# Cross-attention operands of a decoder layer: k's bf16 pieces copied straight into their rows, q's stored once and reloaded in 4 KB runs

**Profile.** One profiled execution on the slowest core, in us unless ns is written; L12 is line 12 of the kernel. 1 busy time (PEld: TensorE's weight loads), 2 busy tenths in 40 slices (PEclk: granted clock), 3 DMA queues, 4 the chain that ended last, 5 costly groups with the idle time before them and its releaser, 6 DMA issues.

```text
span 330.4 us, 10345 instructions
## 1 busy us (share of the span) xinstructions
PE 260.3 (79%) x4101; PEld 167.3 (51%) x4102; DVE 174.3 (53%) x527; ACT 169.8 (51%) x250; POOL 119.1 (36%) x162
## 2 busy tenths in 40 slices
PE   2646459969989989989969989978822499999960
PEld 1434326435745746646635654534411168778750
DVE  1135524426766766766645766523456126676760
ACT  1202027855776777767746877857810125444430
POOL 9025204105027027127116117120032005676673
PEclk9999559989999999999989999979985569999996
DMA  6001999953944945945833953951091223100000
GB/s 188 16 16 31 277 365 313 258 122 97 279 109 161 255 110 182 233 132 176 204 84 120 249 117 137 247 147 34 4 204 22 52 59 80 50 19 31 21 19 7
DMA packets 42707, 43.17 MB, mean 131 GB/s; under 512 B 3345, under 2 KB 38932, under 8 KB 41504
## 3 DMA queue, kind: packets, MB, share of 16 engines
q1 hardware_dynamic: 39520, 38.69, 43.8%
q0 software_dynamic: 1248, 2.14, 2.0%
q10 hardware_dynamic: 1888, 1.64, 2.0%
HBM read 25.52 MB, written 17.39 MB: 130 GB/s over the span
## 4 chain that ended last, share of the span: by engine, by line
PE 36%; issue 18%; DMA 16%; POOL 13%; DVE 7%; SPq 6%; ACT 3%; POOLq 0%; DVEq 0%; ACTq 0%
PE psO L368 9%; PE psS L368 8%; PE psY L368 8%; PE psX L368 7%; POOL out L1301 7%; DMA kst<-k_parts 6%; DMA k_parts<-ksplit 4%; SPq L321 4%; DMA slots<-x2s,slot 2%; POOL slots L780 2%; DMA xTb<-xT 2%; PE psG L1196 1%; SPq L354 1%; DMA oT<-outputs_and_sums 1%; ACT p L533 1%
## 5 line engine op out<-in xcount | busy, mean ns | idle before, releaser
L519 ACT ACTIVATE p<-psS 128x1024 f32<-128x1024 f32 x128 | 127.0, 1025 | 61.5 <-PE psS L368 61.1
L368 PE MATMUL psS<-qst,kst 128*32 128x512 bf16 x1024 | 82.3, 391 | 14.0 <-issue 10.0
L368 PE MATMUL psO<-p,vaug 128*32 128x256 f32 x1024 | 81.8, 389 | 3.1 <-ACT p L519 2.5
L368 PEld LDWEIGHTS psS<-qst,kst 128*32 128x32 bf16 x1024 | 31.2, 99 | 40.1 <-issue 20.0
L368 PEld LDWEIGHTS psO<-p,vaug 128*32 128x32 f32 x1024 | 29.9, 111 | 25.8 <-ACT p L519 12.3
L1301 POOL DMA_INDIRECT out<-y,xs x23 | 23.9, 1038 | 5.1 <-issue 5.1
L780 POOL DMA_INDIRECT slots<-x2s,slot x16 | 16.3, 1020 | 24.7 <-DVE slot L119 20.3
L1166 DVE TENSOR_TENSOR hid<-silu,psU 128x352 f32<-128x352 f32 x23 | 12.0, 522 | 23.1 <-ACT silu L1268 23.1
L1297 POOL TENSOR_TENSOR rstd<-ve,half 128x1 f32<-128x1 f32 x23 | 13.1, 568 | 27.7 <-DVE ve L1183 27.5
L1268 ACT ACTIVATE silu<-psG 128x352 f32<-128x352 f32 x23 | 10.7, 465 | 21.5 <-PE psU L1196 21.5
L771 POOL TENSOR_TENSOR rstd<-ve,half 128x2 f32<-128x2 f32 x8 | 5.6, 706 | 43.5 <-DVE ve L577 43.5
(11 more groups left out here) (150 smaller groups left out, 429.9 us busy)
## 6 DMA issues: line engine op xcount, KB each, us to landing
kst<-k_parts SPq DMA_DIRECT2D x16, 384.0 KB, 5.6
qst<-q_parts SPq DMA_DIRECT2D x16, 256.0 KB, 6.7
outputs_and_sums<-oS SPq DMA_DIRECT2D x7, 512.0 KB
k_parts<-ksplit SPq DMA_DIRECT2D x8, 384.0 KB, 3.3
q_parts<-qsplit SPq DMA_DIRECT2D x16, 192.0 KB, 3.5
gu<-gate_up SPq DMA_DIRECT2D x1, 2816.0 KB, 11.3
ctxb<-ctxT SPq DMA_DIRECT2D x8, 256.0 KB, 3.0
k_parts<-ksplit SPq DMA_DIRECT2D x8, 256.0 KB, 3.9
```

The source lines that it names most:

```text
L368: return nc.tensor.matmul(out_, l, r, start=start, stop=stop, **k)
L519: nc.scalar.activation(p2[:, c % NP2, :], psS[:, c % 2, :], ACT.Exp, scale=SCALE, bias=-CEILING).then_inc(probs_ready, 1)
```

**Old kernel.**

- time, median of 3 runs: 334.17 us (331.83 to 334.36)
- the profiled execution: 332.2 us, span 330.4 us
- PE busy: 260.3 us (79%)
- DVE, ACT, POOL busy: 174.3, 169.8, 119.1 us
- moved by DMA: 43.17 MB in 42707 packets, 38932 of them under 2 KB
- DMA queue of the sync engine: 39520 packets, 38.69 MB, 43.8% of the 16 engines' span
- chain that ended last: PE 36%, issue 18%, DMA 16%, POOL 13%

**Computes.**

```python
x = _layernorm(x + self_attention(x))            # one head of 128
q = (x @ Wq + bq).reshape(B, 256, 16, 8)
k = (ctx @ Wk + bk).reshape(B, 512, 16, 8)
v = (ctx @ Wv + bv).reshape(B, 512, 16, 8)
scores = jnp.einsum('blhe,bshe->bhls', q, k)
A = jax.nn.softmax(scale * scores, axis=-1)
out = jnp.einsum('bhls,bshd->blhd', A, v)        # then Wo, bo
x = _layernorm(x + out)
x = _layernorm(x + expert_of_argmax(x))          # top-1 of 8 experts
```

**Patch.** k's pieces no longer pass through DRAM: eight transfers copy a piece of `ksplit` each, in pieces of 1 KB, straight into 16 rows of `kst`. q's three pieces are stored once (they were stored in 8 slots), and six transfers load them into `qst`, whose layout is turned so that a row of one half is one run of 4 KB. The order in the sync queue is now: q's store, k's copies, q's loads, then the loads of the next context and the next x. GpSimd makes the low pieces of q and the middle and low pieces of k ahead of the scatter of the previous sequence's rows, where the scatter stood between them.

```diff
-Q_SLOTS, K_SLOTS = 8, 5
-K_FROM = (1, 2, 0)
+PIECES_OF_ROWS = ((0, 0), (1, 0), (2, 0), (0, 1), (1, 1), (2, 1), (0, 2), (1, 2))
...
-    qst = sb("qst", [P, 2, U, 2, S], BF16)
+    qst = sb("qst", [P, 2, 2, U, S], BF16)
...
-    qd = nc.dram_tensor("q_parts", [Q_SLOTS, P, S], BF16).ap()
-    kd = nc.dram_tensor("k_parts", [K_SLOTS, P, SC], BF16).ap()
+    qd = nc.dram_tensor("q_parts", [NP, P, S], BF16).ap()
...
             if "k2" in steps:
                 q = 1 - p
+                if i >= 0:
+                    sp.wait_ge(qst_in, QST_IN * (i + 1))
+                sp.wait_ge(qlow_ready, i + 2)
+                sp.dma_start(qd.rearrange("n p s -> p n s"), qsplit[:]).then_inc(qd_in, 16)
+                if i >= 1:
+                    sp.wait_ge(scores_done, CH * i)
+                sp.wait_ge(klow_ready, i + 2)
+                for n, (_, piece) in enumerate(PIECES_OF_ROWS):
+                    sp.dma_start(kst[16 * n:16 * n + 16, q], ksplit[:, piece]).then_inc(kst_in, 16)
+                sp.wait_ge(qd_in, QD_IN * (i + 2))
+                if i == -1:
+                    sp.wait_ge(qst_cleared, 1)
+                for first in range(0, ROWS, NP):
+                    n = min(NP, ROWS - first)
+                    for half in range(2):
+                        sp.dma_start(qst[16 * first + half:16 * (first + n):2, q, half].rearrange("p u s -> p (u s)"),
+                                     qd[0:n].rearrange("n (e h u) s -> h (n e) (u s)", h=2, u=U)[half]).then_inc(qst_in, 16)
                 if i + 2 < B:
                     sp.wait_ge(filled[BANK["v2"]], number("v2", i))
                     load_ctx(i + 2)
-                if i >= 0:
-                    sp.wait_ge(kst_in, KST_IN * (i + 1))
-                sp.wait_ge(klow_ready, i + 2)
-                for first in range(0, K_SLOTS, NP):
-                    n = min(NP, K_SLOTS - first)
-                    sp.dma_start(kd[first:first + n].rearrange("n p s -> p n s"), ksplit[:, 0:n]).then_inc(kd_in, 16)
-                if i >= 0:
-                    sp.wait_ge(qst_in, QST_IN * (i + 1))
-                sp.wait_ge(qlow_ready, i + 2)
-                for first in range(0, Q_SLOTS, NP):
-                    n = min(NP, Q_SLOTS - first)
-                    sp.dma_start(qd[first:first + n].rearrange("n p s -> p n s"), qsplit[:, 0:n]).then_inc(qd_in, 16)
-                sp.wait_ge(kd_in, KD_IN * (i + 2))
-                if i >= 1:
-                    sp.wait_ge(scores_done, CH * i)
-                k_rows = kd.rearrange("n (r u) s -> (n r) (u s)", u=U)
-                for n, first in enumerate(K_FROM):
-                    at, size = 3 * 16 * n, 16 * min(NP, Q_SLOTS - 3 * n)
-                    sp.dma_start(kst[at:at + size, q].rearrange("p u s -> p (u s)"),
-                                 k_rows[16 * first:16 * first + size]).then_inc(kst_in, 16)
                 load_next_x(i)
-                sp.wait_ge(qd_in, QD_IN * (i + 2))
-                if i == -1:
-                    sp.wait_ge(qst_cleared, 1)
-                for half in range(2):
-                    sp.dma_start(qst[half:P:2, q, :, half, :],
-                                 qd.rearrange("n (e h u) s -> h (n e) (u s)", h=2, u=U)[half]).then_inc(qst_in, 16)
...
-                              kst[:, p, u, kt * P + 32 * n:kt * P + 32 * n + 32], qst[:, p, u], tile_position=(0, 32 * n))
+                              kst[:, p, u, kt * P + 32 * n:kt * P + 32 * n + 32], qst[:, p, :, u, :], tile_position=(0, 32 * n))
...
             elif name == "k2": (VectorE)
                 if i >= 0:
-                    dve.wait_ge(kd_in, KD_IN * (i + 1))
+                    dve.wait_ge(kst_in, KST_IN * (i + 1))
...
                 Q.tensor_copy(qsplit[:, 1, :], qrest[:]).then_inc(qmid_ready, 1)
+                pool.wait_ge(qmid_ready, i + 2)
+                Q.tensor_tensor(qsplit[:, 2, :], qrest[:], qsplit[:, 1, :], ALU.subtract).then_inc(qlow_ready, 1)
+                pool.wait_ge(taken[BANK["k2"]], number("k2", i))
+                Q.tensor_copy(ksplit[:, 1, :], krest[:]).then_inc(kmid_ready, 1)
+                pool.wait_ge(kmid_ready, i + 2)
+                Q.tensor_tensor(ksplit[:, 2, :], krest[:], ksplit[:, 1, :], ALU.subtract).then_inc(klow_ready, 1)
             if i > 1 and "y2" in steps:
                 scatter(i - 1)
             if "k2" in steps:
-                pool.wait_ge(taken[BANK["k2"]], number("k2", i))
-                Q.tensor_copy(ksplit[:, 1, :], krest[:]).then_inc(kmid_ready, 1)
-                pool.wait_ge(qmid_ready, i + 2)
-                Q.tensor_tensor(qsplit[:, 2, :], qrest[:], qsplit[:, 1, :], ALU.subtract).then_inc(qlow_ready, 1)
-                pool.wait_ge(kmid_ready, i + 2)
-                Q.tensor_tensor(ksplit[:, 2, :], krest[:], ksplit[:, 1, :], ALU.subtract).then_inc(klow_ready, 1)
```

More of the change, by code:

```diff
@@ L278, in attention @@
     heads_ready, vaug_cleared = sem("heads_ready"), sem("vaug_cleared")
-    kd_in, qd_in, kst_in, qst_in, qst_cleared = (sem(n) for n in ("kd_in", "qd_in", "kst_in", "qst_in", "qst_cleared"))
-    QD_IN, KD_IN, QST_IN, KST_IN = 3 * 16, 2 * 16, 2 * 16, 3 * 16
+    qd_in, kst_in, qst_in, qst_cleared = (sem(n) for n in ("qd_in", "kst_in", "qst_in", "qst_cleared"))
+    ROWS = len(PIECES_OF_ROWS)
+    QD_IN, QST_IN, KST_IN = 16, 6 * 16, ROWS * 16
     scores_done, probs_ready, pv_done, o_taken = (sem(n) for n in ("scores_done", "probs_ready", "pv_done", "o_taken"))
@@ L786, in _ @@
         Q.memset(half[:], -0.5).then_inc(half_set, 1)
-        Q.memset(qst[:].rearrange("p b u h s -> p (b u h s)").bitcast(F32), 0.0).then_inc(qst_cleared, 1)
+        Q.memset(qst[:].rearrange("p b h u s -> p (b h u s)").bitcast(F32), 0.0).then_inc(qst_cleared, 1)
         Q.memset(vaug[:, :, :, :, 2 * E:32], 0.0).then_inc(vaug_cleared, 1)
```

**Forecast.** TensorE bounds the kernel, with DMA on the end's path only at the seams. Seams 5, first load 2 and clock 3 sum to 10 us, of which 9 were counted: 325 us, range 319 to 331 us.

**Effect.** The kernel now needs 5.1% less time.

The changed kernel takes 314.82 us (median, 313.69 to 317.25), beside 333.34 us of the kernel before. The ratio is 0.949, with an interval of 0.944 to 0.954: 18.5 us faster. The prediction said 325 us, 319 to 331. Some executions fall into a slower state, some per cent longer: ratios and their intervals leave them out, medians do not.

The account below looks back on a forecast made before the run.

Parts of the forecast that it names:

- The operands land 4 to 5 us earlier: In a round like that of the 168 us seam, operands land 4 to 5 us earlier, beyond TensorE's 2.6 us wait.
- the store's round trip through DRAM: At the 168 us seam, the change takes the k_parts store (5.16 us) and its round trip out of the chain.
- the scatter ahead of k's pieces: At the 168 us seam, two GpSimd scatter instructions (1.07 and 0.96 us) leave the chain ahead of k's pieces.
- About 5 us of the 10.0 us at the seams: Of 10.0 us that scores wait over seven seams, releaser not shown, about 5 us is regained.
- the short gaps look like another limit: Gaps of 0.4 to 0.9 us in the waits at four seams have another limit and should stay.
- Some 3 us of clock: After long waits TensorE's clock stood at 0.50 for 3 us, in two places; about 1.5 us each is regained.
- About 2 us of the first load of qst: The first load of qst costs 4.0 us of waiting, of which about 2 us is regained.

**Why the prediction was too high by 10 us.**

The change saved 18.5 us where 9 were predicted. The direction and the place were right; the size was half.

**The main cause.** At the seam between two rounds (the last scores of one, the first of the next) TensorE waits for the operands of the next. In the kernel before they landed 24.0 us after the round's start, where TensorE needed them at 22.4 us (in round 3, the fourth of eight). At each of the seven seams the first scores started 0.09 us after that landing. The new order (the loads of the next context and x behind the operands' transfers in the sync queue, the scatter behind the low pieces on GpSimd) starts the transfers about 2 us earlier, and at six seams the wait is gone. The order alone, with every transfer as before, took 315.0 us; the full change 314.8 us. The new routes alone (k's straight copies, q stored once) took 323.5 us, and on top of the order they added nothing that can be measured.

**"The operands land 4 to 5 us earlier": near as a number, but not for the reason given.** They land 3.9 us earlier in round 3 (20.1 against 24.0), 5.4 us in round 4, whose seam at 168 us the prediction read, and 2.4 to 6.1 us in rounds 1 to 6. But the credit went to the wrong part. The prediction took the gain from the store's round trip through DRAM and from the scatter ahead of k's pieces. The round trip's removal gave the smaller part: fifteen issues take their own time (eight copies 5.2 to 6.3 us, six loads 4.3 to 5.9 us in the queue). First issue to last landing went from 14.9 to 13.5 us in round 3, from 16.2 to 13.7 us in round 4, and not down at all in round 6. The scatter was one of two gates. The other, which the prediction did not see, is the next context's load, which stood ahead of the stores in the same queue and waited for v2's product. With the scatter alone moved behind the pieces there was no gain (332.9 to 341.7 us, beside 331.0 to 340.0 us of the kernel before in the same series). With the loads of the next context and x alone moved behind the transfers the kernel took 322.8 us, with both 315.0 us.

**"About 5 us of the 10.0 us at the seams; the short gaps look like another limit": this step failed.** The prediction took back only half of the idle time that the profile shows ahead of the scores at the seams, and left the short gaps in place. They were the same wait: there too the scores started 0.09 us after the last landing, and with the operands in time all six seams behind the first fell to 1.11 us between scores. And the labelled 10.0 us were too few: measured from scores to scores the seams cost 13.6 us. Of the rest, 1.8 us stood as gaps of 0.4 to 1.0 us under other products at three seams, and some 1.8 us does not show as idle time at all. The Trainium skill, "Perfetto Trace Analysis", section "Tensor Engine Instruction (MATMUL, LD_WEIGHTS)", says that the end of a matmul in the profile is estimated and not observed. The trace fits that: at the fourth seam 1.51 us of delay showed as 0.84 and 0.42 us of idle time. That the estimate is what hides the rest is not shown. What was saved at the seams is 10.6 us, since round 0 still waits 3.0 us beside the loads of the weights.

**"Some 3 us of clock": about right.** After the waits of 2.5 and 2.6 us the granted clock was 0.50 for 3 us, and from the first to the third scores of the round it took 5.14 and 5.13 us where it takes 3.45 us now: 3.4 us. The shorter dip behind the last seam (0.61 in the 3 us from 218 us) is gone too, and the first half of the last round is 1.1 us shorter. Granted clocks of 0.50 and 1.00 are the 1.2 and the 2.4 GHz of TensorE.

**"About 2 us of the first load of qst": right.** The first scores start 2.6 us earlier, and 0.6 us of that is lost again in the first chunks.

**A term that was missing.** VectorE's small instruction for the softmax's shift took 0.6 to 1.1 us beside GpSimd's low piece of k, and takes 0.17 us now. The interval of the chunk behind it fell by 0.14 to 0.62 us in six rounds, 1.9 us in all. This counts only where the seam behind it no longer waits: with GpSimd's order changed alone these intervals are as short (2.17 us), and the kernel was no faster. The Trainium skill, "SBUF — State Buffer", section "SBUF: two separate sides", says that VectorE and GpSimd share a pair of ports as an exclusive lock. It concerns a VectorE instruction that runs in a two-port mode, or that has two inputs in SBUF while GpSimd's reads SBUF too. Whichever of the two engines starts first then has the ports for the whole instruction, and the other is blocked. The trace agrees: the shift that took 1.10 us began 0.14 us after GpSimd's instruction and ended 0.09 us after it. That the shift ran in such a mode is not shown by itself.

**The sum.** 10.6 (seams) + 3.4 (clock) + 2.0 (first load) + 1.9 (shift) = 17.9 us. The last round's first half adds 1.1 us, and longer waits for the attention's rows in the last two rounds take 1.2 us back. That is 17.8 us, against 17.6 us between the last scores of the two traces. The tail and the experts gave 0.9 us more. That last part was not followed up.

**What to carry to other kernels.**

When a transfer is late, ask which of all the things ahead of it opens last, on every engine and in its own queue. Two gates that open at nearly the same time look like one, and removing either alone brings less than both: here a ratio of 0.969 with one, no gain with the other, and 0.949 with both. Read a stall as the distance between two instructions of the same kind, compared with that distance where nothing waits, and not as the sum of the labelled gaps. A wait that is covered has no more to give: once the order had bought 0.4 to 1.3 us of slack at the six seams behind the first, fewer packets and bytes on the same path bought nothing that could be measured.

**What the runs showed of the hardware.**

- A VectorE instruction of 128x2 elements took 1.10 us beside GpSimd's subtraction of 128x512 elements, and 0.17 us without it. With GpSimd's order changed alone and the transfers as before it was 0.17 us too; with the queue's order changed alone it stayed at 0.7 to 1.1 us from round 1 on. So the order of the transfers has no part in it.
- An issue of a copy of 128 KB from 128 partitions into 16 took 0.61 us of the sync queue (median of 64, 0.59 to 1.75), with 4.4 us from issue to landing.
- TensorE's clock: waits of 2.5 and 2.6 us between busy stretches were followed by 3 us at 0.50; in the kernel after, a wait of 2.8 us at the first seam was followed by no such stretch. With the new order and q's new way, and k through DRAM, a wait of 3.5 us at that seam was followed by 3 us at 0.57. What makes the difference is open. PE of the kernel after, by windows (length, busy, clock, DMA share, GB/s):

```profile
66.00:69.00 3.00, 0.19 (x8) 1.00 0.49 111
69.00:72.00 3.00, 3.00 (x60) 1.00 0.41 133
72.00:75.00 3.00, 3.00 (x64) 1.00 0.44 175
```

  The wait fills the first window, and the two behind it are at full clock.
